# First layer's attention: 142 rows and keys cut as 128+14 instead of 5 tiles of 114 rows and two halves of 71 keys, with row tiles of 64 in two places

## What was changed

The first layer's rows and keys are tiled as 128 plus 14. In the first attention each head has one tile of 128 rows by 128 keys (the block of rows 0 to 127 and keys 128 to 141, which the mask hides whole, is not computed), and the last 14 rows of four heads share one tile of 56 rows by 142 keys. The second attention has 128 by 142 tiles for each head, and the last 14 rows of all eight heads are one tile of 112 rows in its second step. The queries are stored with the head as the innermost index. The first scores are issued for two images in turn, one image's key head in array rows 0 to 63 and the other's in rows 64 to 127; odd lanes take their key heads in the other order. The two query projections (plain and rotated) use the halves of the array likewise, with the latent vector held twice. All of a step's transposes are done in one turn; the keys' 128 part is copied out by ScalarE, the rest by VectorE. Some transposes of narrow pieces become products with the identity into four column tiles. The host prepares the masks and packs the two projection weights in one array. The core of the diff:

```diff
 G = H // KVH
-CR = 114
-NCH = 5
-RW = NCH * CR
+TM = 128
+TR = T - TM
...
+        def head_of(l, step):
+            return step if l % 2 == 0 else 1 - step
...
+        def keep_PT_main(it, l, tag, step):
+            need(nc.scalar, it, l, f"pt_done_{tag}{step}")
+            nc.scalar.activation(heads(l, tag, step)[:, :, :TM], ps[l][:, X, :].rearrange("p (i n) -> p i n", n=TM), ACT.Copy).then_inc(s(f"PTm_{tag}{step}"), 1)
+        def keep_PT_rest(it, l, tag, step):
+            need(nc.vector, it, l, f"pt_done_{tag}{step}")
+            copy = nc.vector.tensor_copy
+            if tag == "a":
+                copy(heads(l, tag, step)[:, :, TM:], ps[l][:, Y, :G * TR].rearrange("p (n i) -> p i n", i=G))
+                ins = copy(PTr[:TR, l, head_of(l, step), :G * TR].rearrange("p (i n) -> p i n", n=TR),
+                           ps[l][:TR, Y, 64:64 + G * TR].rearrange("p (n i) -> p i n", i=G))
+            else:
+                ins = copy(PTr[:, l, step, :TM], ps[l][:, Y, :TM])
+                if step:
+                    copy(PTm[:, l, :, TM:], ps[l][:, Y, TM:TM + H * TR].rearrange("p (n h) -> p h n", h=H))
+                    ins = copy(PTr[:, l, :, TM:], ps[l][:, Y, 256:256 + 2 * TR].rearrange("p (o n) -> p o n", n=TR))
+            ins.then_inc(s(f"PTr_{tag}{step}"), 1)
...
                     yield 25 + 10 * a
                     for l in lanes:
                         need(act, it, l, f"nb_a{a}")
-                        for bank, c0, n in PARTS:
-                            for i in range(n):
-                                ins = a_(P[:, l, c0 + i], ps[l][:CR, bank, T * i:T * i + T], ACT.Exp,
-                                         bias=nb[:, l, a, c0 + i:c0 + i + 1], scale=rq[:, l, c0 + i, a:a + 1],
-                                         accum_out=rsum[:, l, a, c0 + i:c0 + i + 1])
+                        k = head_of(l, a)
+                        for c in range(NCH):
+                            rows, keys, src = (TM, TM, ps[l][:, X, TM * c:TM * c + TM]) if c < G else (G * TR, T, ps[l][:G * TR, Y, :T])
+                            ins = a_(P[:rows, l, c, :keys], src, ACT.Exp, bias=nb[:rows, l, k, c:c + 1], scale=rq[:rows, l, c, k:k + 1],
+                                     accum_out=rsum[:rows, l, k, c:c + 1])
                         ins.then_inc(s(f"exp_a{a}"), 1)
                     yield 29 + 10 * a
                     for l in lanes:
-                        keep_PT(a_, act, it, l, "a", a, 0, ACT.Copy)
+                        keep_PT_main(it, l, "a", a)
...
+            def stationary(ap):
+                return ap if len(ap.shape) == 2 else ap.rearrange("p n g -> p (n g)")
+            def scores_a(lanes, step):
+                def part(l, out, rows, columns, keys, start):
+                    k = head_of(l, step)
+                    mm(ps[l][:rows, out[0], out[1]:out[1] + keys], stationary(q[HD * k:HD * k + HD, l][columns]), kT[HD * k:HD * k + HD, l, :keys],
+                       start=start, stop=False, skip_group_check=True)
+                for g in range(G):
                     for l in lanes:
+                        part(l, (X, TM * g), TM, (slice(None), slice(0, TM), g), TM, g == 0)
+                for l in lanes:
+                    part(l, (Y, 0), G * TR, (slice(None), slice(TM, T)), T, True)
+                for l in lanes:
+                    mm(ps[l][:, X, :], identb[:], consts["maskm"][:], start=False, stop=True, skip_group_check=True)
+                    c0 = HD * head_of(l, step)
+                    mm(ps[l][:G * TR, Y, TM:T], identb[c0:c0 + G * TR, c0:c0 + G * TR], consts["maskt"][c0:c0 + G * TR], start=False, stop=True,
+                       skip_group_check=True).then_inc(s(f"s_done_a{step}"), 1)
+            def scores_b(lanes, step):
+                for l in lanes:
+                    for j in range(G):
+                        bank, at = (X, T * j) if j < 3 else (Y, 0)
+                        ins = mm(ps[l][:, bank, at:at + T], qbd[:, l, :TM, 2 * j + step], k2T[:, l], start=True, stop=True)
+                    if step:
+                        ins = mm(ps[l][:H * TR, Y, T:2 * T], stationary(qbd[:, l, TM:]), k2T[:, l], start=True, stop=True)
+                    ins.then_inc(s(f"s_done_b{step}"), 1)
+            def transposes_a(l, step):
+                for g in range(G):
+                    tr(ps[l][:, X, TM * g:TM * g + TM], P[:, l, g, :TM], ident[:])
+                tail = G * TR
+                tr(ps[l][:, Y, :tail], P[:tail, l, G, :TM], ident[:tail, :tail])
+                tr(ps[l][:TR, Y, 64:64 + tail], P[:tail, l, G, TM:T], ident[:tail, :tail]).then_inc(s(f"pt_done_a{step}"), 1)
+            def transposes_b(l, step):
+                for j in range(G):
+                    tr(ps[l][:, X, TM * j:TM * j + TM], P[:, l, j, :TM], ident[:])
+                for j in range(G):
+                    ins = mm(ps[l][32 * j:32 * j + 32, Y, :TM], P[:, l, j, TM:], ident[:], start=True, stop=True)
+                if step:
+                    tail = H * TR
+                    tr(ps[l][:, Y, TM:TM + tail], P[:tail, l, G, :TM], ident[:tail, :tail])
+                    for j in range(G):
+                        ins = mm(ps[l][32 * j:32 * j + 32, Y, 256:256 + 2 * TR], P[:tail, l, G, TM:], ident[:tail, :tail].rearrange("p (n h) -> p h n", h=H)[:, 2 * j:2 * j + 2],
+                                 start=True, stop=True)
+                ins.then_inc(s(f"pt_done_b{step}"), 1)
+            def attend(it, lanes, tag, turns, scores, transposes, before):
+                for step in range(2):
+                    yield turns[step][0]
+                    for l in lanes:
+                        need(pe, it, l, *(before if step == 0 else (f"PTm_{tag}0", f"PTr_{tag}0")))
                         settle(pe)
+                    scores(lanes, step)
+                    yield turns[step][1]
                     for l in lanes:
+                        need(pe, it, l, f"P_{tag}{step}")
+                        settle(pe)
+                        transposes(l, step)
...
-                        tr(ps[l][:64, X, TH * u:TH * u + TH], cn[:, l, u, :64], ident[:TH, :TH])
+                        for half in (0, 64):
+                            mm(ps[l][half:half + 64, X, TH * u:TH * u + TH], cn[:, l, u, :64], ident[:TH, :TH], start=True, stop=True)
                         ins = tr(ps[l][:, X, T + TH * u:T + TH * u + TH], cn[:, l, u, 64:], ident[:TH, :TH])
                     ins.then_inc(s("cT_done"), 1)
...
                         need(pe, it, l, "kv_kept" if r == 0 else "q_0")
-                        for w, bank in (("wqa", X), ("wqp", Y)):
-                            for c in range(2):
-                                ins = mm(ps[l][:, bank, T * c:T * c + T], consts[w][:, 2 * r + c], cqT[:, l], start=True, stop=True)
+                        for c in range(2):
+                            for bank, rows in ((X, slice(0, 64)), (Y, slice(64, 128))):
+                                ins = mm(ps[l][:, bank, T * c:T * c + T], consts["wq2"][rows, 2 * r + c], cqT[rows, l], start=True, stop=True)
                         ins.then_inc(s(f"q_done_{r}"), 1)
                 yield 19
                 for l in lanes:
...
-                    for i in range(NCH):
-                        ins = mm(ps[l][:CR, Y, 2 * i:2 * i + 2], qsq[:, l, CR * i:CR * i + CR], consts["half_sum"][:], start=True, stop=True)
-                    ins.then_inc(s("qss_done"), 1)
-                yield from attend(it, lanes, "a", ((22, 28, 30), (32, 38, 40)), lambda l, a: scores(it, l, "a", a, kT[HD * a:HD * a + HD, l],
-                                                    lambda i: q[HD * a:HD * a + HD, l, CR * i:CR * i + CR], True), ("kT", "qss"))
+                    for g in range(G):
+                        mm(ps[l][:, Y, 2 * g:2 * g + 2], qsq[:, l, :TM, g], consts["half_sum"][:], start=True, stop=True)
+                    mm(ps[l][:G * TR, Y, 2 * G:2 * G + 2], stationary(qsq[:, l, TM:]), consts["half_sum"][:], start=True, stop=True).then_inc(s("qss_done"), 1)
+                yield from attend(it, lanes, "a", ((22, 28), (32, 38)), scores_a, transposes_a, ("kT", "qss"))
             def second(it, lanes):
                 yield 0
                 for l in lanes:
-                    need(pe, it, l, "PT_a11")
+                    need(pe, it, l, "PTm_a1", "PTr_a1")
+                    settle(pe)
                     for r in range(2):
-                        for u in range(2):
-                            for k in range(KVH):
-                                def cut(columns):
-                                    return columns if u == 0 else columns.rearrange("p (h u n) -> p h u n", h=2, u=2)[:, :, 1]
-                                c = RW * k + 2 * T * r
-                                ins = mm(cut(ps[l][HD * k:HD * k + HD, r, :2 * T]), v[:, l, u, HD * k:HD * k + HD], cut(PT[:, l, u, c:c + 2 * T]),
```

(118 more changed lines are left out.)

101 lines of the change are left out of this document (45 added, 56 removed).

## The computation

```python
h = concat([tokens(x), txt], axis=1)                       # [64, 142, 128]
# first attention, on layernorm(h)
c_q, c_kv = rms(x @ W_DQ, q_ln_w), rms(x @ W_DKV, kv_ln_w)  # 64 and 128 wide
q = rms(concat([c_q @ W_UQ, rope(c_q @ W_QR)]), q_head_norm_w)   # 8 heads of 64
k = rms(concat([c_kv @ W_UK, rope(x @ W_KR)]), k_head_norm_w)    # 2 heads of 64
v = c_kv @ W_UV
scores = einsum('bhqd,bhkd->bhqk', q, repeat(k, 4)) * 64 ** -0.5
scores = where(tril(ones((142, 142))), scores, -inf)
out = (softmax(scores) @ repeat(v, 4) + x @ W_VR) @ W_O
# second attention, on layernorm(h + out)
scores = einsum('bqhd,bkhd->bhqk', x @ Wq + bq, x @ Wk + bk) / sqrt(16)
o = (softmax(scores) @ (x @ Wv + bv)) @ Wo + bo
...   # routed experts, second layer, routed tiles: untouched
```

## The kernel as it stood

| kernel before | |
|---|---|
| median of three runs | 5180.28 us (5152.06 to 5192.75) |
| the profiled execution's span | 5185.4 us |
| instructions | 68563 |
| PE busy over the span | 3108.3 us (60%), 18427 instructions |
| PE weight loads | 2540.4 us (49%) |
| VectorE / ScalarE / GpSimd busy | 2763.4 / 1806.1 / 2469.3 us |
| 600 to 2250 us (inside the layer), PE busy | 485.72 + 475.11 + 482.24 of 1650 us, granted clock 0.74 to 0.77 |
| same stretch, VectorE / ScalarE | 976.7 / 755.8 us |

### Profiler output for the unedited kernel

One profiled execution on the slowest core, in us unless ns is written; L12 is line 12 of the kernel. 1 busy time (PEld: TensorE's weight loads), 2 busy tenths in 40 slices (PEclk: granted clock), 3 DMA queues, 4 the chain that ended last, 5 costly groups with the idle time before them and its releaser, 6 DMA issues. The chain is left out here.

```text
span 5185.4 us, 68563 instructions
## 1 busy us (share of the span) xinstructions
PE 3108.3 (60%) x18427; PEld 2540.4 (49%) x18427; DVE 2763.4 (53%) x8685; ACT 1806.1 (35%) x6716; POOL 2469.3 (48%) x3487
## 2 busy tenths in 40 slices
PE   5688888888888888888640945555553212122110
PEld 2367777777777777777530944444442101111110
DVE  0055555656566655565460546555656526666661
ACT  0044444444444444444320511111110035565550
POOL 0023333333333333333205047777771279999986
PEclk9877777767777777787755966666665555555555
DMA  9500000000000000000013210000001121111114
GB/s 338 132 4 7 8 8 6 7 7 8 8 7 6 6 7 8 8 7 5 12 42 103 65 32 22 22 22 22 22 21 59 55 71 43 43 52 43 43 32 110
DMA packets 238134, 197.46 MB, mean 38 GB/s; under 512 B 37789, under 2 KB 226995, under 8 KB 233290
## 3 DMA queue, kind: packets, MB, share of 16 engines
q1 hardware_dynamic: 193306, 151.93, 10.1%
q0 software_dynamic: 27296, 19.18, 1.6%
q10 hardware_dynamic: 17344, 23.63, 1.3%
HBM read 130.97 MB, written 65.68 MB: 38 GB/s over the span
## 5 line engine op out<-in xcount | busy, mean ns | idle before, releaser
L1465 POOL TENSOR_SCALAR f_pieces<-f_hn,f_slope,f_shift 128x128 f32<-128x128 f32 x986 | 769.6, 796 | 11.7 <-POOL f_shift L1459 7.8
L383 POOL TENSOR_SCALAR l_rstd<-l_mv 71x2 f32<-71x2 f32 x192 | 38.5, 201 | 1121.6 <-DVE l_mv L441 1116.3
L1567 DVE COPY_PREDICATED f_hs<-f_mask,f_pieces 128x512 f32<-128x512 uint8 x510 | 389.7, 764 | 274.8 <-POOL f_pieces L1465 256.7
L697 PE MATMUL l_ps<-l_c_ident,l_P 114*71 114x114 f32 x2560 | 424.6, 330 | 119.9 <-DVE l_P L464 99.0
L697 PEld LDWEIGHTS l_ps<-l_c_ident,l_P 114*71 114x71 f32 x2560 | 361.9, 187 | 181.9 <-DVE l_P L464 125.4
L1480 ACT ACTIVATE f_pieces<-f_hn,f_shift,f_slope 128x128 f32<-128x128 f32 x1054 | 422.3, 483 | 0.0
L470 ACT ACTIVATE l_PT<-l_ps 71x342 f32<-71x342 f32 (+1 forms) x512 | 178.3, 404 | 371.4 <-PE l_ps L697 370.6
L455 DVE TENSOR_REDUCE l_nb<-l_ps 114x3 f32<-114x426 f32 (+1 forms) x512 | 240.1, 519 | 117.7 <-PE l_ps L690 98.4
L686 PE MATMUL l_ps<-l_kT,l_q 64*114 64x142 f32 x1280 | 289.4, 396 | 10.3 <-DVE l_PT L470 10.2
L631 ACT ACTIVATE l_P<-l_ps,l_nb,l_rq 114x142 f32<-114x142 f32 x640 | 288.9, 477 | 16.0 <-DVE l_nb L544 16.0
L470 DVE COPY l_PT<-l_ps 71x342 f32<-71x342 f32 (+1 forms) x512 | 202.2, 443 | 163.7 <-PE l_ps L697 159.8
(11 more groups left out here) (261 smaller groups left out, 8475.8 us busy)
## 6 DMA issues: line engine op xcount, KB each, us to landing
pt_x<-in_x SPq DMA_DIRECT2D x24, 1568.0 KB
f_w<-in_f_w SPq DMA_DIRECT2D x136, 144.5 KB
sorted<-pt_zeros ACTq DMA_DIRECT2D x13, 1024.0 KB
l_h<-h SPq DMA_DIRECT2D x128, 71.0 KB
f_x<-sorted SPq DMA_DIRECT2D x34, 256.0 KB
y<-f_y SPq DMA_DIRECT2D x34, 256.0 KB
f_x<-sorted SPq DMA_DIRECT2D x80, 64.0 KB
y<-f_y SPq DMA_DIRECT2D x80, 64.0 KB
```

Source lines behind the costliest of these rows:

```text
L697: ins = tr(ps[l][:TH, bank, CR * i:CR * i + CR], P[:, l, c0 + i, TH * khalf:TH * khalf + TH], ident[:CR, :CR])
L1465: make_pieces(lambda dst, src, a, b: gp.tensor_scalar(dst, src, a, b, ALU.mult, ALU.add), i, j, range(OF_ACT, GB * GRID), "pool_pieces")
L1567: ins = v_.copy_predicated(hs[:, j], mask[:, q, g - 1], pieces[:, q, g - 1])
```

## On the chip

The kernel now needs 2.7% more time.

The changed kernel takes 5315.91 us (four runs, 5312.48 to 5320.81) where the kernel before took 5175.99 us in the same comparison: 2.7% slower, ratio 1.0274 with a 95% interval of 1.0235 to 1.0314. The forecast was 4890 us. Router, experts and second layer take as long as before: the router's first product starts 126 us later (2716.12 instead of 2589.83 us), which is all of the difference of the two spans.

A forecast was written before the change was run, and what follows sets the result against it. TensorE sets the first layer's pace, busy 61.90 of 71 us per period. Attention stretch 38.5 to 31-32, projections perhaps 2, value products under 1: about 9 us, times 32, 290 off 5180, giving 4890 us, range 4770 to 5060.

The forecast's parts named there:

- strides would cost little: First layer's weight loads: strides of 4 or 8 elements, even at twice 0.10 us, hide behind a product of 142 columns.
- TensorE's time falls by the share of columns: Attention stretch: streamed columns per image fall from 10950 to 7342, a third less, taking TensorE from 34.65 to 23.2 us.
- the prediction's terms: TensorE savings per period: attention stretch 34.65 to 23.2 us, paired query projections about 4 us, value products under 1 us.
- the attention stretch follows TensorE down to 31 or 32 us: Attention stretch takes 31 to 32 us instead of 38.5, not fully following TensorE; ScalarE and VectorE fall to about 20 each.
- the projections give back about 2 us per period: Paired query projections give back about 4 us per period, of which VectorE's rotary work leaves perhaps 2.
- The prediction's own way to a slower kernel: Row tiles run serially, strided loads take 0.3 us: 6 us lost per image against 2.7 saved, near 5380 us; slower 0.06.

## Afterwards

### Why the prediction was wrong

The forecast was 4890 us, and the changed kernel took 5316 where the kernel before took 5176. The main cause of the slowdown is the layout: the change stores the queries, their squares, the masked queries (the second attention's queries times a mask by head, made on GpSimd) and the attention's outputs with the head innermost, so TensorE loads weights with a stride of 4 or 8 elements. With contiguous reads and all else unchanged (the products then use other columns than they should) the changed kernel took 5197 us instead of 5316; with strides put into the kernel before, at unchanged tiles, that kernel went from 5180 to 5346 us. Of the 426 us between forecast and measured time, the strides are 119; the other 307 are a gain that did not come without them either.

- **That strides would cost little** is the step that failed first. The prediction reckoned with twice 0.10 us for a strided load and held that this hides behind a product of 142 columns, for which it had taken 271 ns. The doubling was right (114 columns at the full clock: 0.10 to 0.21 us). The product was mis-sized: 271 ns stood at a granted clock of 0.50 and the load's 0.10 us at 1.00. At 1.00 the product takes 0.14 us (ten in 1.43 us), less than the strided load; the granted clock in the layer was 0.75 on average, between these two levels. The second scores went from 5.6 to 8.5 us per period. The head sums (a head's sums of squares), whose products have two columns and hide nothing, went from 2.1 to 4.5; with contiguous weights they took 3.2, much of it at the low clock, where a strided load of 128 columns costs hardly more than a contiguous one (1.94 against 1.80 us for eight). The Trainium skill, page "SBUF — State Buffer", section "Door 1: The DMA port swizzle", says that consecutive SBUF accesses to one line of 16 bytes run at full bandwidth and that each access to a new line pays a penalty. By that rule a stride of four 32-bit values already goes to a new line each time, as a stride of eight does, and the runs agree for the full clock: 0.21 us at stride 4, and second scores at stride 8 at 0.23 us (4.51 over 20) per instruction. A stride of 2 was not tried.
- **That TensorE's time falls by the share of columns** held in part. With contiguous weights it is busy 56.0 us per period instead of 62.9; the prediction's terms come to about 46. In the attention stretch (from the second scores to the first attention's value products) it was to fall from 34.65 to 23.2 us, and fell on average from 36.3 to 30.6. The projections halved, first scores and transposes shrank, but the second scores hardly did (5.6 to 5.3), and the small pieces cost more than their columns: value products 8.1 us instead of 6.6, latents with keys and values 5.8 instead of 3.5.
- **That the attention stretch follows TensorE down to 31 or 32 us** was the other failed step, and in time the larger one. The prediction named the chain of maximum, exponential, division, transpose and copy, but had no price for it: it took 31 to 32 us, somewhat above TensorE's 23.2 and ScalarE's and VectorE's busy time of about 20 each. That busy time was nearly right (21.10 and 22.91 us in one period of 41.41 us with contiguous weights). On average this stretch took 41.3 us before and 40.6 us with contiguous weights, while TensorE's idle time in it rose from 4.9 to 10.0 us. With ScalarE's exponentials cut to one or two wide instructions per step, their sums and the last 14 rows left out, it took 32.4 us, and the kernel 4934 us. So this chain holds the stretch, although ScalarE and VectorE are each busy for little more than half of it. Part of that gain is a higher granted clock (0.82 instead of 0.77), and whether the same cut would have given the kernel before as much was not tried.
- **That the projections give back about 2 us per period** failed in the same way. From the keys' and values' products to the second scores it took 12.3 us before and 12.1 with contiguous weights, though the projections themselves fell from 6.4 to 3.3. GpSimd's masked queries (4.25 us for two images) end the stretch, and the new order waits for both images' before the first score of either. Without them, the second scores reading a constant, it took 9.3 us, and the kernel 5076 instead of 5197 us. Row-tiled projections alone, put into the kernel before, where each image waits only for its own, gave 9.1 us there but only 19 us of the kernel's time.
- **The prediction's own way to a slower kernel**, with a chance of 0.06, was strided loads of 0.3 us each and row tiles that run one after the other, ending near 5380 us. It named the right cause. But the load was 0.24 us for 128 columns, the row tiles overlapped (projections 6.4 to 3.4 us per period), and the kernel ended at 5316 us. It was given too small a chance.

In sum: TensorE's work fell by 6.9 us per period without the strides, and its idle time rose by 6.8 us, from 8.8 to 15.6; the strides then added the 4.2 us by which the period grew. How much of the added idle time belongs to waiting for both images before the first score was not tried apart.

### What to carry to other kernels

Before changing a layout, ask which engine reads it as weights: price a load at the full clock, against the product behind it at the full clock, not against a row of the low clock. And when an engine that is busy 88% of a period gets less to do, walk the chain of the others through one period. Here, in the changed kernel with contiguous weights (5197 us), shorter work on an engine at 45% was worth 264 us, and GpSimd's masked queries with the wait for them 121 us, while all that the new tiles save on TensorE left the kernel where it was (5197 us against 5180). Issuing two images' products in turn also joins their waits.

### What the runs showed of the hardware

- A 32-bit weight load with a stride of 4 elements took 0.21 us for 114 columns (at the full clock) and 0.24 us for 128, the latter at a granted clock of 0.50 as at 0.97. Contiguous ones took 0.10 and 0.12 us at the full clock, and 0.22 us for 128 columns at 0.50. So the stride doubled the load at the full clock and hardly changed it at the low one.
- Two row tiles of 64 rows ran at the same time: 16 instructions of 142 columns in 1.24 us at a granted clock of 1.00, 2.27 us at 0.50, that is 0.08 and 0.14 us each, where single ones took 0.14 and 0.27 us.
- Less work on TensorE by itself brought little clock (0.75 in the layer before, 0.77 with contiguous weights and 11% less busy time), while the kernel with short exponentials had 0.82 with TensorE busy 82% of the time. What sets it was not settled.
